# Expert layers of a decoder: padded second inner piece, table reads of four values, weights applied at PSUM, combination of four tiles at once

## The diff under test

The gated layer's inner size of 176 is padded to 256: the second piece of H, of its transpose and of the down weights has 128 rows, and the padding is set to zero once. TensorE, SyncE and VectorE read four table values every fourth block. The weight of a pick travels as one more value in the scattered row (130 values in place of 129); layer 1 multiplies by it in the copy out of PSUM, layer 0 in an added ScalarE instruction per block. The combination takes four tiles at once, in pairwise sums on VectorE, with its buffers in the space of the experts' weights.

```diff
-    ROW = DIM + 1
+    ROW, PLACE, WEIGHT = DIM + 2, DIM, DIM + 1
+    PIECES, PADDED = [0, 128], 256
+    GROUP = 4
...
-        H = sb("H", [128, H_RING, hidden])
+        H = sb("H", [128, H_RING, PADDED])
...
-        YL = sb("YL", [128, YL_RING, K * DIM])
+        YL = expert_w[:, 0:YL_RING * GROUP * K * DIM].rearrange("p (c t k) -> p c t k", c=YL_RING, t=GROUP)
...
+        dve.tensor_copy(rows[:, g % ROWS_RING, 0:T, :, WEIGHT], weight[:, 0:T, :]).then_inc(placed, 1)
...
+    AT_ONCE = 4
+    def read_at(at, engine, table, b, last):
+        if b % AT_ONCE == 0 and exists(b):
+            values = nc.values_load_multi_w_load_instructions(table[0:1, b:b + AT_ONCE], engines=[engine],
+                                                              min_val=0, max_val=last)[1]
+            at.update(zip(range(b, b + AT_ONCE), values))
...
-        for p, (first, size) in enumerate(PIECES):
-            mm = pe.transpose(PS[0:size, HT_BANK + x % 2, 128 * p:128 * p + 128],
-                              H[:, x % H_RING, first:first + size], st.ident[:, :])
+        for first in PIECES:
+            mm = pe.transpose(PS[:, HT_BANK + x % 2, first:first + 128], H[:, x % H_RING, first:first + 128], st.ident[:, :])
...
-        for p, (_, size) in enumerate(PIECES):
-            mm = pe.matmul(PS[:, Y_BANK + x % 2, 0:DIM], HT[0:size, x % 2, 128 * p:128 * p + 128],
-                           expert_w[0:size, bass.ds(at + (WIDTH + 128 * p), DIM)], start=(p == 0), stop=(p == 1))
+        for p, first in enumerate(PIECES):
+            mm = pe.matmul(PS[:, Y_BANK + x % 2, 0:DIM], HT[:, x % 2, first:first + 128],
+                           expert_w[:, bass.ds(at + (WIDTH + first), DIM)], start=(p == 0), stop=(p == 1))
...
-        if gated:
-            for p, (_, size) in enumerate(PIECES):
-                dve.tensor_copy(HT[0:size, x % 2, 128 * p:128 * p + 128],
-                                PS[0:size, HT_BANK + x % 2, 128 * p:128 * p + 128]).then_inc(hT_copied, 1)
-        else:
-            dve.tensor_copy(HT[:, x % 2, :], PS[:, HT_BANK + x % 2, 0:256]).then_inc(hT_copied, 1)
+        dve.tensor_copy(HT[:, x % 2, :], PS[:, HT_BANK + x % 2, 0:PADDED]).then_inc(hT_copied, 1)
...
-        act.activation(Y[:, x % Y_RING, :], PS[:, Y_BANK + x % 2, 0:DIM], ACT.Copy).then_inc(y_copied, 1)
+        act.activation(Y[:, x % Y_RING, :], PS[:, Y_BANK + x % 2, 0:DIM], ACT.Copy,
+                       scale=XS[:, x % XS_RING, WEIGHT:ROW]).then_inc(y_copied, 1)
+    def weigh_act(act, b):
+        x = b % BODY
+        act.wait_ge(y_copied, b + 1)
+        act.activation(Y[:, x % Y_RING, :], Y[:, x % Y_RING, :], ACT.Copy, scale=XS[:, x % XS_RING, WEIGHT:ROW])\
+           .then_inc(weighed, 1)
...
+    def combine_dve(dve, m):
+        c, tiles = m % YL_RING, slice(GROUP * m, GROUP * m + GROUP)
+        dve.wait_ge(yl_loaded[c], 16 * (m // YL_RING + 1))
+        done, width = LEVELS * m, K * DIM // 2
+        while width >= DIM:
+            part = YL[:, c, :, 0:width]
+            dve.tensor_tensor(out=part, in0=part, in1=YL[:, c, :, width:2 * width], op=ALU.add).then_inc(x_added, 1)
+            done, width = done + 1, width // 2
+            dve.wait_ge(x_added, done)
+        dve.tensor_tensor(out=st.X[:, tiles, :], in0=YL[:, c, :, 0:DIM], in1=st.X[:, tiles, :], op=ALU.add).then_inc(x_added, 1)
+        if out_dram is None:
+            dve.wait_ge(x_added, done + 1)
+            for n in range(GROUP * m, GROUP * m + GROUP):
+                dve.bn_stats(st.stats[:, n, :], st.X[:, n, :]).then_inc(stats_done, 1)
```

More of the change, by code:

```diff
@@ L1212, in routed_experts @@
     where_f, where = sb("where_f", [128, TB, K]), sb("where", [128, ROWS_RING, TB, K], INT32)
-    weight = sb("weight", [128, TILES, K])
+    weight = sb("weight", [128, TB, K])
     region_of, region_i = sb("region_of", [128, E]), sb("region_i", [128, E], INT32)
@@ L1217, in routed_experts @@
     pad_f, pad_row = sb("pad_f", [128, E]), sb("pad_row", [128, E], INT32)
-    nth_i, nth = sb("nth_i", [128, NB], INT32), sb("nth", [128, NB])
+    nth = sb("nth", [128, NB])
     past = sb("past", [1, NTH, E])
@@ L1496, in batch_dve @@
         for k in range(K):
-            for value, out in ((slot_, where_f[:, 0:T, k]), (route_, weight[:, first:first + T, k])):
+            for value, out in ((slot_, where_f[:, 0:T, k]), (route_, weight[:, 0:T, k])):
                 yield from link(dve.tensor_tensor(out=product_, in0=hits[:, k, 0:T, :], in1=value, op=ALU.mult))
@@ L1500, in batch_dve @@
         after(dve, scattered[g % ROWS_RING], scattered_until(g))
-        dve.tensor_copy(rows[:, g % ROWS_RING, 0:T, :, DIM].bitcast(INT32), ids[:, first:first + T, :]).then_inc(placed, 1)
+        dve.tensor_copy(rows[:, g % ROWS_RING, 0:T, :, PLACE].bitcast(INT32), ids[:, first:first + T, :]).then_inc(placed, 1)
+        dve.tensor_copy(rows[:, g % ROWS_RING, 0:T, :, WEIGHT], weight[:, 0:T, :]).then_inc(placed, 1)
         dve.tensor_copy(where[:, g % ROWS_RING, 0:T, :], where_f[:, 0:T, :]).then_inc(placed, 1)
@@ L1507, in scatter_pool @@
         if j == 0 and k == 0:
-            pool.wait_ge(placed, 2 * g + 2)
+            pool.wait_ge(placed, 3 * g + 3)
             pool.wait_ge(rows_ready, batches[g][0] + batches[g][1])
@@ L1685, in exists, with load_sp @@
         return 0 <= b < NB
-    def load_sp(sp, b):
+    AT_ONCE = 4
[4 more added lines that the diff above has]
+            at.update(zip(range(b, b + AT_ONCE), values))
+    def load_sp(sp, b, at):
         i, x = divmod(b, BODY)
@@ L1691, in load_sp @@
         after(sp, target_ready, b - XS_RING + 1)
-        at = sp.value_load(row_at[0:1, b:b + 1], min_val=0, max_val=SPARE + (E - 1) * 128)
+        after(sp, y_copied if gated else weighed, b - XS_RING + 1)
         sp.dma_start(XS[:, x % XS_RING, :], rows_dram[bass.ds(at, 128), :]).then_inc(block_loaded[c], 16)
@@ L1699, in turn_x_pe @@
         pe.transpose(PS[:, XT_BANK + x % 2, 0:128], XS[:, x % XS_RING, 0:DIM], st.ident[:, :]).then_inc(x_turned, 1)
-    def expert_at(eng, table, b, step):
-        return eng.value_load(table[0:1, b:b + 1], min_val=0, max_val=(E - 1) * step)
     def gate_up_pe(pe, b, at):
@@ L1709, in gate_up_pe @@
                   start=True, stop=True).then_inc(gu_ready, 1)
-    PIECES = [(0, 128), (128, hidden - 128)]
     def turn_h_pe(pe, b):
@@ L1715, in turn_h_pe @@
         after(pe, h_ready, b + 1)
-        after(pe, hT_copied, len(PIECES) * (b - 1) if gated else b - 1)
-        for p, (first, size) in enumerate(PIECES):
-            mm = pe.transpose(PS[0:size, HT_BANK + x % 2, 128 * p:128 * p + 128],
-                              H[:, x % H_RING, first:first + size], st.ident[:, :])
+        after(pe, hT_copied, b - 1)
+        for first in PIECES:
+            mm = pe.transpose(PS[:, HT_BANK + x % 2, first:first + 128], H[:, x % H_RING, first:first + 128], st.ident[:, :])
         mm.then_inc(h_turned, 1)
@@ L1723, in down_pe @@
         x = b % BODY
-        after(pe, hT_copied, len(PIECES) * (b + 1) if gated else b + 1)
+        after(pe, hT_copied, b + 1)
         after(pe, y_copied, b - 1)
-        for p, (_, size) in enumerate(PIECES):
-            mm = pe.matmul(PS[:, Y_BANK + x % 2, 0:DIM], HT[0:size, x % 2, 128 * p:128 * p + 128],
-                           expert_w[0:size, bass.ds(at + (WIDTH + 128 * p), DIM)], start=(p == 0), stop=(p == 1))
+        for p, first in enumerate(PIECES):
+            mm = pe.matmul(PS[:, Y_BANK + x % 2, 0:DIM], HT[:, x % 2, first:first + 128],
+                           expert_w[:, bass.ds(at + (WIDTH + first), DIM)], start=(p == 0), stop=(p == 1))
         mm.then_inc(y_ready, 1)
@@ L1739, in gelu_act @@
         after(act, h_summed, b + 1)
-        act.activation(H[:, x % H_RING, :], H[:, x % H_RING, :], ACT.Gelu).then_inc(h_ready, 1)
+        act.activation(H[:, x % H_RING, 0:hidden], H[:, x % H_RING, 0:hidden], ACT.Gelu).then_inc(h_ready, 1)
     def bias_dve(dve, b, at):
@@ L1745, in bias_dve @@
         after(dve, h_turned, b - H_RING + 1)
-        dve.tensor_tensor(out=H[:, x % H_RING, :], in0=PS[:, GU_BANK + x % 2, 0:WIDTH],
+        dve.tensor_tensor(out=H[:, x % H_RING, 0:hidden], in0=PS[:, GU_BANK + x % 2, 0:WIDTH],
                           in1=bias_rows[:, bass.ds(at, hidden)], op=ALU.add).then_inc(h_summed, 1)
@@ L1759, in gated_dve @@
         after(dve, h_turned, b - H_RING + 1)
-        dve.tensor_tensor(out=H[:, x % H_RING, :], in0=PS[:, GU_BANK + x % 2, hidden:WIDTH], in1=G[:, x % 2, :],
+        dve.tensor_tensor(out=H[:, x % H_RING, 0:hidden], in0=PS[:, GU_BANK + x % 2, hidden:WIDTH], in1=G[:, x % 2, :],
                           op=ALU.mult).then_inc(h_ready, 1)
@@ L1781, in target_dve @@
         y_free(dve, b)
-        dve.tensor_copy(target[:, x % Y_RING:x % Y_RING + 1], XS[:, x % XS_RING, DIM:ROW].bitcast(INT32))\
+        dve.tensor_copy(target[:, x % Y_RING:x % Y_RING + 1], XS[:, x % XS_RING, PLACE:PLACE + 1].bitcast(INT32))\
            .then_inc(target_ready, 1)
@@ L1798, in store_pool @@
```

(59 more changed lines are left out.)

## The program it belongs to

```python
# layer 0, per expert e: buf[e] holds the tokens routed to e
h = gelu(einsum('ecd,edf->ecf', buf, w1) + b1[:, None, :])     # F = 256
eo = einsum('ecf,efd->ecd', h, w2) + b2[:, None, :]
out = zeros_like(xf).at[st].add(eo_flat[slot] * w)             # w: weight of the pick
# layer 1, E = 16, K = 4, I = 176
g = einsum('th,eih->tei', x, gate_proj)
u = einsum('th,eih->tei', x, up_proj)
act = silu(g) * u
y = einsum('tei,ehi,te->th', act, down_proj, combine_w)
y = y + silu(x @ shared_gate_w.T) * (x @ shared_up_w.T) @ shared_down_w.T
x = x + y
```

## Where the time went without the edit

| what | value |
|---|---|
| time, median of 3 runs | 3529.36 us (3527.34 to 3543.93) |
| profiled execution: its time, its span | 3526.72 us, 3525.0 us |
| mean granted TensorE clock | 0.917 |
| 1600 to 1700 us, in the block loop of layer 0 | PE busy 97.97 us, clock 1.00, DMA 0.32 |
| 3000 to 3100 us, in the block loop of layer 1 | PE busy 100.00 us, clock 1.00, DMA 0.27 |
| 3400 to 3525 us, mostly the combination of layer 1 | DVE busy 91.08 us, ACT 87.33 us, DMA 0.63, 179 GB/s |
| combination of layer 0 on the chain that ended last | first load 1723.64 us, next stage's first step 1791.15 us |
| combination of layer 1 on the same chain | first load 3424.03 us, last sum 3520.90 us |
| a 128x512 sum of two SBUF operands on VectorE (L759) | 749 ns |
| a 128x128 sum of the same kind (L1832) | 292 ns |

### One profiled run, no edit

The page is one execution under the profiler, slowest core; times in us unless marked ns, Lnnn a source line. Parts: engine busy times, 40 slices in busy tenths (PEclk is TensorE's granted clock), DMA queues, the critical chain, the costliest instruction groups (busy, mean ns, idle before and its releaser), DMA issues.

```text
span 3525.0 us, 87534 instructions
## 1 busy us (share of the span) xinstructions
PE 2971.8 (84%) x27299; PEld 2302.9 (65%) x27299; DVE 2411.8 (68%) x6977; ACT 1886.0 (54%) x5595; POOL 1602.5 (45%) x1905
## 2 busy tenths in 40 slices
PE   4999889999999999689459998999766556999980
PEld 3666689999999999567336665666533334777750
DVE  6777756777777777767756667899755565444448
ACT  3555478778878877433444444555533312444447
POOL 2222153355445454456313334666466665555540
PEclk9999999999999999899769998999877777999995
DMA  7000000000000000233310001000111113222237
GB/s 200 14 12 12 10 9 5 9 14 13 14 13 17 14 13 11 69 86 88 102 38 1 0 1 26 22 24 21 56 41 47 47 47 85 77 76 77 77 88 212
DMA packets 185224, 157.48 MB, mean 45 GB/s; under 512 B 42480, under 2 KB 160704, under 8 KB 184768
## 3 DMA queue, kind: packets, MB, share of 16 engines
q1 hardware_dynamic: 159552, 101.32, 10.8%
q0 software_dynamic: 25344, 52.15, 4.4%
HBM read 89.58 MB, written 63.79 MB: 44 GB/s over the span
## 4 chain that ended last, share of the span: by engine, by line
PE 71%; DVE 15%; issue 5%; DMA 2%; SPq 2%; ACT 2%; POOL 2%; DVEq 1%; ACTq 0%; POOLq 0%
PE PS L1708 8%; PE PS L1727 7%; PE PS L636 6%; PE PS L605 6%; PE PS L614 3%; PE PS L203 3%; PE PS L227 3%; PE PS L1718 3%; PE PS L213 2%; PE PS L941 2%; PE PS L178 2%; PE PS L1699 2%; PE PS L593 2%; PE PS L971 2%; DMA moe_YL<-moe_results 2%
## 5 line engine op out<-in xcount | busy, mean ns | idle before, releaser
L1802 POOL DMA_INDIRECT moe_results<-moe_Y,moe_target x408 | 393.2, 964 | 321.7 <-ACT moe_Y L1794 206.3
L1510 POOL DMA_INDIRECT moe_slots<-moe_rows,moe_where x384 | 380.3, 990 | 191.0 <-issue 110.3
L689 ACT ACTIVATE cross_E<-PS,cross_neg_top 128x128 f32<-128x128 f32 x1024 | 361.0, 371 | 30.6 <-DVE cross_neg_top L749 30.1
L1708 PE MATMUL PS<-moe_expert_w,moe_xT 128*128 x816 | 318.1, 472 | 0.0
L1727 PE MATMUL PS<-moe_expert_w,moe_HT 128*128 (+1 forms) x1632 | 312.6, 298 | 0.2
L743 DVE TENSOR_REDUCE cross_top<-PS 128x4 f32<-128x512 f32 x256 | 176.6, 690 | 191.8 <-PE PS L605 190.2
L295 ACT ACTIVATE l_E<-l_E 128x512 f32<-128x512 f32 x256 | 161.5, 631 | 235.8 <-DVE l_E L358 234.1
L636 PE MATMUL PS<-cross_B,cross_CT 128*128 128x128 f32 x2048 | 271.5, 276 | 12.1 <-DVE X L771 12.1
L636 PEld LDWEIGHTS PS<-cross_B,cross_CT 128*128 128x128 f32 x2048 | 260.3, 191 | 28.7 <-issue 13.6
L1760 DVE TENSOR_TENSOR moe_H<-PS,moe_G 128x176 f32<-128x176 f32 x272 | 92.8, 341 | 270.2 <-ACT moe_G L1753 269.3
L605 PE MATMUL PS<-cross_KVT,cross_QA 128*128 128x128 f32 x2048 | 271.6, 276 | 4.1 <-ACT cross_E L689 3.4
(11 more groups left out here) (333 smaller groups left out, 8121.4 us busy)
## 6 DMA issues: line engine op xcount, KB each, us to landing
moe_XS<-moe_slots SPq DMA_DIRECT2D x408, 64.5 KB
moe_YL<-moe_results SPq DMA_DIRECT2D x64, 256.0 KB, 3.1
moe_YL<-moe_results SPq DMA_DIRECT2D x64, 128.0 KB, 2.0
moe_results<-moe_Y,moe_target POOLq DMA_INDIRECT x408
moe_slots<-moe_rows,moe_where POOLq DMA_INDIRECT x384, 2.4
craw<-in_ctx SPq DMA_DIRECT2D x32, 128.0 KB, 2.7
cross_C<-in_ctx SPq DMA_DIRECT2D x64, 64.0 KB, 2.3
l_cn<-in_ctx SPq DMA_DIRECT2D x16, 256.0 KB, 2.8
```

The source lines that it names most:

```text
L689: act.activation(E[:, u % E_RING, part], PS[:, S_BANK + u % 2, part], ACT.Exp, scale=SCALE, bias=neg_top[:, u % 2, p:p + 1], accum_out=tot ...
L1510: pool.indirect_dma_start(out=rows_dram[:, :], out_offset=bass.IndirectOffsetOnAxis(ap=where[:, g % ROWS_RING, j, k:k + 1], axis=0), in_=r ...
L1708: pe.matmul(PS[:, GU_BANK + x % 2, 0:WIDTH], xT[:, x % 2, :], expert_w[:, bass.ds(at, WIDTH)], start=True, stop=True).then_inc(gu_ready, 1)
L1802: pool.indirect_dma_start(out=y_dram[:, :], out_offset=bass.IndirectOffsetOnAxis(ap=target[:, x % Y_RING:x % Y_RING + 1], axis=0), in_=Y[: ...
```

## A guess before measuring

TensorE was taken to bound layer 1's loop and to remain its limit, near 1.5 us a turn. The terms 68 + 13 + 20 + 15 - 3 = 113 us gave 3416 us, range 3375 to 3455.

## Timing with the edit

Run time went down by 2.7%.

The changed kernel takes 3441.22 us (median of 4 runs, 3437.63 to 3444.95) against 3536.64 us before on the same chip (3527.34 to 3549.84): a ratio of 0.9728, 95% interval 0.9689 to 0.9766. The profiled execution took 3444.95 us, with a span of 3443.2 us against 3525.0 us.

The account below looks back on a forecast made before the run.

Parts of the forecast that it names:

- The padded piece: Layer 1's loop: equal pieces remove idle weight loads, 0.22 to 0.30 us a block over 272 blocks; 68 us saved.
- The reads in layer 0: Layer 0's loop: only the reads change, saving 0.1 us a block over 136 blocks, 13 us.
- the strongest way to a slower kernel: A group of four reads empties TensorE's queue: 102 groups, unhidden, cost 184 us, time about 3600 us; slower chance 0.04.
- The combination of layer 0: Layer 0's combination: sums and statistics for four tiles take 2.7 us a group, some 47 us in all; 20 us saved.
- The combination of layer 1: End of layer 1: transfers set the time, 21 MB at 230 to 260 GB/s, 80 to 90 us; 15 us saved.
- The rest: Extra copies in routing and the zeroing: a cost of about 3 us.

## Afterwards

### Why the prediction was right in its total and wrong in its parts

The forecast was 3416 us (3375 to 3455), 113 us less than the earlier median of 3529.36 us; measured were 3441.22 us, a ratio of 0.9728 (0.9689 to 0.9766). The main causes of the gain are two. The combination of the experts' results became 69 us shorter (26.1 in layer 0, 42.9 in layer 1). The down product of layer 1 no longer goes from 128 rows to 48 and back: with the 48 rows put back alone, layer 1's loop grew from 435.2 to 494.7 us, 59.5 us. The reads of four values took part of the gain away: with single reads the two loops took 40.4 us less, and the kernel 3391.29 us, a ratio of 0.9622 (0.9591 to 0.9652) to the kernel before.

**The padded piece.** Forecast was a gain of 68 us in layer 1's loop, from equal pieces, read off weight loads that sat idle for 0.24 us a block around the 48-row piece. The mechanism was right: these waits vanished with the padding and came back, again 0.24 us a block, with the 48 rows. The size was near by luck, for two errors went opposite ways. The idle loads were only part of the price: without a read, a turn of TensorE (its work on one block) fell by 0.38 us, from 1.75 us with 48 rows to 1.37 us with 128. And the reads, to which the forecast gave no cost in layer 1, came out in the shorter turn: its average from 3000 to 3300 us was 1.57 us. So the loop fell from 484.8 to 435.2 us, 49.6 us; with single reads, as before the change, it fell to 422.3 us, 62.5 us.

The Trainium skill, TensorEngine Tiling (Array Packing), Key Properties, says that "Changing tiling mode (not just tile) drains the TensorE". The idle weight loads at each change of rows would fit that if 48 rows count as another mode, which the page does not say and no run here shows.

**The reads in layer 0.** Forecast was a gain of 13 us in layer 0's loop, as if one read of four cost less than four reads. This step failed, in sign: the loop grew from 215.5 to 246.5 us, and with single reads on all engines it took 219.0 us. A read of four held the weight load behind it back by 1.24 us on average in layer 0 and 1.05 us in layer 1, a single read by 0.39 us; what was queued on TensorE covered the long stop only in part. In layer 0 VectorE reads too, each engine waits for the other, and the timeline has a stop of either in every four blocks. Most of the loss hangs on VectorE's: with single reads on VectorE alone the loop took 222.8 us, 23.7 us less, and single reads on the other engines took off 3.8 us more. Whether VectorE's stop would cost as much without TensorE's, no run shows. The ScalarE instruction added to each block is not the cause: without it the loop took 245.9 us.

The prediction also named these reads as the strongest way to a slower kernel, at 1.8 us, unhidden, for each of 102 groups, 184 us. Against single reads the groups cost 40.4 us in all, 0.8 us each in layer 0 and 0.2 us in layer 1: the mechanism was real, its price over four times too high.

The Trainium skill, Runtime: NRT & Kernel Launch, Instruction fetch mechanics, gives about 200 ns for each register of a load from HBM, in bulk too. The tables here lie in SBUF, and the stops were 1.05 to 1.24 us for four values and 0.39 us for one: the same order, and no more can be said, since no run here reads a register from HBM.

**The combination of layer 0.** Forecast was 20 us, measured 26.1 us. Right in mechanism: VectorE set its pace before (busy 63.5 of 67.6 us), and its sums and statistics for four tiles at once take 35.9 us.

**The combination of layer 1.** Forecast was 15 us, measured 42.9 us. The forecast was right that transfers would set the end, but this term was mis-sized: it took 230 to 260 GB/s as their rate, the best stretches of the kernel before. There the transfers waited for buffers, which VectorE and ScalarE freed. With 16 tiles in the ring of the kernel before and nothing else changed, VectorE was busy throughout and the end took 88.3 us in place of 101.1 us. With VectorE's work halved as well (84.1 to 41.8 us) the transfers ran at 383 GB/s. Their size is not the reason: with four transfers of 256 KB in place of each one of 1 MB the end took 58.9 us against 58.2 us.

**The rest.** 3 us were put down for the added copies and the zeroing; all other stages came out 5.8 us longer between the two profiled executions. The first x transpose of layer 0 came at 1509.6 to 1511.8 us in the changed kernel and its variants and at 1508.1 and 1508.8 us in two executions without the change, so about 2 us of it lie in layer 0's routing. The stretch up to layer 1's loop differs by 15 us from run to run, and the cost there stays open.

That the total fell within the range is partly luck. Against the forecast layer 0's loop came out 44 us worse, layer 1's loop 18 us worse and the rest 3 us worse, and the two combinations 34 us better. What stays open is what an engine does during a read: no row shows it, and only its place, its count and the runs without it were used here.

### What to carry to other kernels

A register read stands in an engine's queue, and it is paid when its stop is longer than the work queued behind it can cover. Here single reads of 0.39 us were hidden in layer 1's turns of 1.76 us; in the shorter turns they cost about 0.13 us each, and four in one, a stop about three times as long, cost 0.79 us. So making a loop faster can lay bare what it hid, and gathering reads can cost more than it saves. Where two engines wait for each other, a stop of either holds up both. Before taking a transfer rate from a trace as a ceiling, see whether the transfers waited for buffers. And try full rows for a short operand in a stream of full ones: here 128 rows in place of 48 made the loop 59.5 us shorter.

### What the runs showed of the hardware that was not expected

- In a stream of products over 128 rows, cutting one piece to 48 rows made the stream slower. The turn took 1.75 us with 48 rows in the second down piece (3099.79 to 3101.55 us in the timeline of that run), 1.37 us with 128. The Trainium skill, TensorE: Matmul & The Clock Gate, Why this matters for your kernels, says that a single product over 32 rows takes the same time as one over 128; no run here has one by itself, and in this stream the turn with the shorter one was 0.38 us longer.
- 64 transfers of 256 KB moved the combination's data as fast as 16 of 1 MB (58.9 against 58.2 us) once the same 4 MB were in flight. The Trainium skill, DMA: Bandwidth & Descriptors, Bandwidth, asks for transfers of 1 MiB or more for 75% of the peak; here the measurement decides, and the size made no difference to this stage.
- A copy out of PSUM on ScalarE took 277 ns, and 368 ns with a scale for each partition. The Trainium skill, ScalarE: Activation LUTs, What ACT_TABLE_LOAD costs, gives about 93 ns for such an operand, which agrees. It is off the path here.
